# A delta-rule recurrence moved from VectorE's per-head lanes to TensorE maps of a block-diagonal state

## Chip, cores and metric

One Trainium2 chip, all 8 cores, one program on each. The time is device microseconds of the slowest core; lower is better. A core has TensorE (PE), VectorE (DVE), ScalarE (ACT), GpSimd (POOL) and SyncE (SP, which here only issues DMAs).

## The reference, cut to what matters

The model is four residual layers: a recurrent mixer, a feed-forward layer with attention and experts, a Fourier layer and the feed-forward layer again. Input is (2, 1024, 128), f32. Only the mixer is touched. With 16 heads of 8, per token and head:

```python
q = q * rsqrt(sum(q * q) + 1e-12); k = k * rsqrt(sum(k * k) + 1e-12)
def step(carry, x):
    vec, St = carry                       # St: (heads, 8, 8)
    ...                                   # vec: a rotation of 64 pairs, gated
    pred = einsum('bhij,bhi->bhj', St, kt)
    delta = vt - pred
    S_new = at * St + bt * (kt[..., :, None] * delta[..., None, :])
    read = einsum('bhij,bhi->bhj', S_new, qt)
    return (vec_new, S_new), (vec_new, read)
m = rmsnorm(reads, per head); vread = rmsnorm(vec_states)
out = (concat([m, vread]) @ W_out + b_out) * sigmoid(og)
```

`at` and `bt` are sigmoids of one number per head. `vec` is a second recurrence of the same layer, a linear one over pairs, which has its own tree of products.

## The kernel before, in words

Four cores share a batch entry and each of them computes the whole mixer of its 1024 tokens. Two layouts are used. In the *channel* layout the 128 partitions are the channels (16 heads x 8) and the tokens lie along the free axis. In the *lane* layout a partition is a segment and a head: 8 segments (`SEG`) of 128 tokens (`ST`) by 16 heads (`H`), and along the free axis lie 8 chunks (`NC`) of 16 tokens (`C`) with 8 numbers a token. There are 64 chunks in all (`CHUNKS`).

The work of the mixer, in order:

1. Projection and causal convolution of keys, queries and values on TensorE (`convolved`, L638), with ScalarE's Silu. SP carries each to lanes, eight DMAs each (L546).
2. Products of keys with keys and queries with keys inside a chunk (`pair_products`, L515, on VectorE and GpSimd), summed per head by TensorE (`head_sums`, L603). GpSimd makes the decays `GAM` (L1096, L1104). VectorE makes the tree's inputs (L905 to L914).
3. `solve` (L1018) works a unit triangle of 16x16 off every lane by forward steps, 15 of two instructions: for 8 columns that depend on the state (`ZW`, VectorE), for 3 of the value columns (`ZU`, VectorE), and for the other 5 (`ZP`, GpSimd).
4. TensorE copies keys and solved weights from lanes to all 128 partitions (head, column), half a segment at a time (`keys_to_banks` L651, `weights_to_banks` L655). On VectorE a chunk is four instructions that each need the one before (L962, L964, L965, L967): weights times state, sum with the solved values, keys times that, sum with the decayed state. ScalarE fills in one column of each sum (L833, L840). The state `S2` is 8 numbers on each of 128 partitions.
5. SP carries deltas and states to lanes again (L570, L578). For each of 16 token positions GpSimd and VectorE multiply and VectorE sums the reads (L1146, L985, L989).
6. Norm of the reads, DMAs back to channels (`reads_out` L582), projection with `W_out` (L744), gate and add (L1011, L1014). GpSimd does the tree for `vec` in between (`fold` L1037 to L1040, `unfold`), then the queries' rates (L1134) and the triangle `PA` (L1136).

Each engine runs its own instruction list in order, and semaphores order them; the order is written out by hand. The gate is a product with 128 rows (L703), to which a bias is added by one of 1 row (L705), for each of eight tiles in turn.

## Time and profile before

| what | value |
|---|---|
| median of 3 runs | 531.13 us (521.48 to 533.28) |
| the profiled execution | 520.64 us, span 518.8 us |
| end of the mixer in it | 249.0 us |
| DVE busy | 366.9 us (71%) |
| PE busy | 357.3 us (69%) |
| POOL busy | 239.9 us (46%) |
| ACT busy | 224.4 us (43%) |

Busy times are sums over the span of the slowest core. TensorE's matmuls are pipelined, and the profile models their ends, so records of two products in a row overlap; what a product costs in a stream is read from the distance of the starts. An f32 product is shown as two instructions, each with a weight load.

### The profile page before, as it was taken

The numbers are of one execution on the slowest core, as the hardware profiler recorded it, in microseconds if no ns is written. First come the engines' busy times: TensorE is split into PE (matmuls) and PEld (weight loads), VectorE is DVE, ScalarE is ACT, GpSimd is POOL, SyncE is SP. The second block draws the span as 40 slices with busy tenths as digits, with TensorE's granted clock in tenths as the row PEclk, the third lists the DMA queues.
The fourth block names the chain that finished last, engine by engine and source line by source line (L and its number), as shares of the span: only waits on it lengthen the run. The fifth ranks groups of instructions, "written<-read, shape, count | busy, mean of one in ns | idle before, by whom it ended". The sixth has DMA issues, their size and how long they took to land.

```text
span 518.8 us, 6037 instructions; the slowest of 8 cores (514.7 to 518.8 us)
## 1 busy us (share of the span) xinstructions
PE 357.3 (69%) x1946; PEld 188.0 (36%) x1946; DVE 366.9 (71%) x811; ACT 224.4 (43%) x444; POOL 239.9 (46%) x296
## 2 busy tenths in 40 slices
PE   0799998145776777002738899979999768538766
PEld 0346575011212237002412222225566356425455
DVE  3589999968888887997882984556633885722644
ACT  1263402223332332000657989986534423417842
POOL 2588999999789402850216944440000120205600
PEclk9999979655555555555956999999999779657969
DMA  7210200030070000001067500000000000353000
GB/s 173 66 42 7 64 14 1 0 40 1 3 213 10 14 9 8 0 0 40 0 211 219 142 2 1 1 0 1 0 2 1 0 1 0 102 146 109 3 0 10
DMA packets 27616, 21.51 MB, mean 41 GB/s; under 512 B 4754, under 2 KB 25922, under 8 KB 27586
## 3 DMA queue, kind: packets, MB, share of 16 engines
q1 hardware_dynamic: 26866, 20.84, 15.1%
q8 instruction: 15, 0.25, 0.2%
q10 hardware_dynamic: 720, 0.30, 0.2%
q14 instruction: 15, 0.12, 0.1%
HBM read 11.38 MB, written 6.34 MB: 34 GB/s over the span
## 4 chain that ended last, share of the span: by engine, by line
DVE 44%; PE 25%; ACT 11%; issue 9%; DMA 5%; SPq 2%; POOL 1%; ACTq 1%; POOLq 0%; DVEq 0%
ACT PX L1925 6%; PE PS L1770 4%; DVE D L964 4%; DVE S L967 4%; DVE P L965 4%; DVE P L962 4%; PE PS L1763 4%; DVE PS L1026 3%; DVE PRD L1025 3%; DVE DEN L2089 3%; PE PS L1789 3%; PE PS L1751 2%; DVE PRQ L985 2%; DMA about<-a_bout 2%; DVE PAIR L515 2%
## 5 line engine op out<-in xcount | busy, mean ns | idle before, releaser
L1925 ACT ACTIVATE PX<-PS 128x1024 f32<-128x1024 f32 (+3 forms) x112 | 85.5, 952 | 16.9 <-PE PS L1723 14.2
L651 PE MATMUL PS<-LQK,spread 32*128 32x512 f32 x32 | 33.1, 1135 | 43.2 <-DVE S L967 24.1
L1646 POOL TENSOR_TENSOR PX<-PX,maskf 128x256 f32<-128x256 f32 (+1 forms) x48 | 43.9, 938 | 34.8 <-ACT PX L1925 34.8
L1751 PE MATMUL PS<-PX,VA 128*32 128x512 f32 (+9 forms) x640 | 54.0, 433 | 4.8 <-POOL PX L1646 4.2
L1723 PE MATMUL PS<-QS,KS 64*128 64x512 bf16 (+9 forms) x320 | 37.8, 308 | 17.2 <-DMA QS<-qs_d 11.0
L840 ACT ACTIVATE P<-S,AC 128x8 f32<-128x8 f32 x64 | 19.7, 307 | 59.4 <-DVE S L967 59.4
L515 POOL TENSOR_TENSOR PAIR<-CY 128x512 f32<-128x512 f32 (+15 forms) x24 | 36.3, 1550 | 2.8 <-ACT CY L773 2.8
L1146 POOL TENSOR_TENSOR PRQ<-PA,DJ 128x64 f32<-128x64 f32 (+15 forms) x16 | 21.5, 1353 | 31.8 <-issue 27.4
L2089 DVE RECIPROCAL DEN<-DEN 128x512 f32<-128x512 f32 (+1 forms) x12 | 33.8, 2820 | 0.4
L1723 PEld LDWEIGHTS PS<-QS,KS 64*128 64x128 bf16 x320 | 12.0, 96 | 58.4 <-ACT PX L1925 33.4
L2088 DVE LOAD_MASK_SELECT DEN<-PS x12 | 0.2, 14 | 45.5 <-PE PS L1751 45.1
L651 PEld LDWEIGHTS PS<-LQK,spread 32*128 32x128 f32 x32 | 7.9, 306 | 67.4 <-DVE S L967 46.2
L1408 POOL TENSOR_TENSOR TKV<-QKF,VF 128x260 f32<-128x260 f32 x1 | 1.2, 1207 | 65.9 <-DVE QKF L1351 65.9
L744 PE MATMUL PS<-awout,RT 128*128 128x128 f32 x16 | 3.8, 431 | 39.6 <-DMA RT<-RO 39.6
L655 PE MATMUL PS<-WS,spread 32*128 32x512 f32 x32 | 30.3, 1056 | 0.0
L603 PE MATMUL PS<-PAIR,pick 128*128 128x336 f32 (+3 forms) x96 | 28.2, 455 | 0.0
L1646 POOL TENSOR_TENSOR PX<-PX,mask_own 128x128 f32<-128x128 f32 x32 | 14.5, 468 | 23.9 <-ACT PX L1925 23.2
L1763 PE MATMUL PS<-HT,fw 128*128 128x512 f32 (+1 forms) x54 | 23.3, 576 | 2.2 <-ACT HT L474 1.8
L638 PE MATMUL PS<-HT,CWT 128*128 128x512 f32 (+3 forms) x48 | 23.5, 646 | 0.7 <-ACT HT L474 0.7
L962 DVE TENSOR_TENSOR P<-PS,S 128x128 f32<-128x128 f32 x64 | 18.6, 291 | 6.9 <-PE PS L655 3.7
L1751 PEld LDWEIGHTS PS<-PX,VA 128*32 128x32 f32 x640 | 14.5, 112 | 22.3 <-POOL PX L1646 11.8
L2141 DVE SCALAR_TENSOR_TENSOR X<-PS,wts,X 128x96 f32<-128x96 f32 x32 | 9.5, 316 | 17.9 <-PE PS L1789 17.3
(319 smaller groups left out, 876.4 us busy)
## 6 DMA issues: line engine op xcount, KB each, us to landing
KS<-ks_d SPq DMA_DIRECT2D x16, 128.0 KB, 3.2
QS<-qs_d SPq DMA_DIRECT2D x16, 128.0 KB, 3.3
KS<-ks_d SPq DMA_DIRECT2D x8, 256.0 KB, 4.2
ks_d<-QP SPq DMA_DIRECT2D x4, 384.0 KB, 2.7
LQK<-CY SPq DMA_DIRECT2D x16, 64.0 KB, 2.6
ks_d<-QP SPq DMA_DIRECT2D x4, 256.0 KB, 2.9
fw<-f_w SPq DMA_DIRECT2D x1, 770.0 KB, 11.0
CBC<-a_conv SPq DMA_DIRECT2D x1, 768.0 KB, 7.1
```

Of the source, the lines that this page charges most:

```text
L515: last = eng.tensor_tensor(to[:, :, first[s]:first[s] + C - later], side[:, :, later:C], bcast(keys[:, :, s], 2, C - later), ALU.mult)
L603: last = pe.matmul(to, pick[:, P - H * (g + 1):2 * P - H * (g + 1)], src[:, g * width:(g + 1) * width], start=(g == 0), stop=(g == SEG - 1))
L638: last = pe.matmul(PS[:, k, skip:CH], CWT[:, 4 * n + j, :], HT[:, t + skip - back:t + CH - back], start=(j == 3), stop=True, skip_group_ch ...
L651: pe.matmul(PS[:, K_BANK[n % 2], :], to_lanes, KD[rows, :, t], start=True, stop=True)
L655: pe.matmul(PS[:, W_BANK[n % 2], :], to_lanes, WS[rows, t, :].rearrange("p t d -> p (t d)"), start=True, stop=True).then_inc(kw_full, 1)
L962: link(v.tensor_tensor(P1[:, n % 2, :, 0:HD], w2, bcast(S2[:, n], 1, C), ALU.mult))
L1646: pool.tensor_tensor(block, block, bcast(L.mask[:], 1, 2 * halves), ALU.mult).then_inc(L.probs_masked, 1)
L1723: last = pe.matmul(PS[:, 2 * (u % DEPTH) + side, at:at + w - c0], KS[g][rows, pair, kt * P:(kt + 1) * P], QS[g][rows, pair, qc * w + c0:(q ...
L1751: last = pe.matmul(PS[32 * h:32 * h + 32, SCORES_BANKS + it % 2, c0:w], VA[g][:, kt, h, :], px[:, i % 2, at:at + w - c0], start=(kt == 0), ...
L1763: last = pe.matmul(PS[:, bank + m, 0:w], fw[:, col + m * P:col + (m + 1) * P], HT[:, c * CH:c * CH + w], start=True, stop=True)
L1925: act.activation(tile(PX[u % PDEPTH][:]), tile(PS[:, k:k + 2, :]), ACT.Exp).then_inc(L.probs_ready, 1)
L2089: link(v.reciprocal(DEN[:, 0:w], DEN[:, 0:w]))
```

## The change

The state becomes a 128x128 matrix, rows (head, key column) and columns (head, value column), of which only the blocks of one head count. For each chunk TensorE makes the map that takes the state over it: `gram` is the product of decayed weights with solved keys, 24 rows (16 tokens and 8 rows that carry the chunk's decay), `inputs_to_chain` is solved keys with values, 16 rows, and `chain` applies the map to the state, 128 rows, onto the same PSUM bank. VectorE multiplies the result by `same_head` (1 inside a head's block) and writes one of three state buffers. `read` applies the state to 16 weights and 16 queries of the chunk, 32 columns. Per half segment (4 chunks) one more product with `back` puts the values into the bank, ScalarE copies it out, and VectorE multiplies it with a triangle `RB` that GpSimd has solved and sums it, in four pieces; from `READS_FROM` on one piece stands behind each chunk's mask. Only the keys are solved on VectorE, from the back of the chunk; the two value solves are gone, and GpSimd solves the 16x16 triangle of query-key products instead. Keys, weights and values reach (token, head) partitions by TensorE transposes (`turned`) and copies of ScalarE and VectorE. The reads are born in the channel layout; their norm is done with small products in three groups.

Also changed: the sums per head use 32 columns of weights in four column groups; the gate's bias is one product a bank, ahead of the others; the angle is projected before the keys, and its trigonometry and all key products are VectorE's, with the tree's inputs moved to chunks 10 to 24; the pair of DMAs for the tree and the later layers' weights (`w_sync`) change places in SP's queue; the vector part's scaling is ScalarE's and its adds GpSimd's.

```diff
-        K_BANK, W_BANK = (2, 3), (0, 1)
+        AHEAD = 5
+        READS_FROM = 36
+        PIECES = 4 * HALVES_N
+        VEC_PIECE = 46
...
-            sp.wait_ge(half_summed, 1)
-            sp.dma_start(VI[PAIRS_N:P, :], VE[0:PAIRS_N, :]).then_inc(first_state, 16)
+            sp.wait_ge(w0_ready, 1)
+            sp.wait_ge(pair_full, SSQ_FULL + 2)
+            for g in range(SEG):
+                sp.dma_start(QW[:, 0, g * ST:(g + 1) * ST], W0[g * H:(g + 1) * H]).then_inc(qw_loaded, 16)
             w_sync(sp)
...
+            sp.wait_ge(qd_ready, 1)
             for g in range(SEG):
-                sp.wait_ge(chunk_done, (g + 1) * NC)
...
+                sp.dma_start(QW[:, 1, g * ST:(g + 1) * ST], LQK[g * H:(g + 1) * H, 0]).then_inc(qw_loaded, 16)
+            sp.wait_ge(r_solved, 1)
+            sp.wait_ge(tree_in, 1)
+            for hs in range(3):
+                rates_in(sp, hs)
+            sp.wait_ge(half_summed, 1)
+            sp.dma_start(VI[PAIRS_N:P, :], VE[0:PAIRS_N, :]).then_inc(first_state, 16)
...
+            def head_sums(bank, src, width):
+
+                for e in range(2):
+                    of = pick[:, (1 - e) * H:(3 - e) * H]
+                    for r in range(SEG // 2):
+                        g = 2 * r + e
+                        last = pe.matmul(PS[2 * H * r:2 * H * (r + 1), bank, 0:width], of,
+                                         src[:, g * width:(g + 1) * width], start=(e == 0), stop=(e == 1))
...
+            def inputs_to_chain(n):
+
+                g, u, i, lanes = half_rows(n)
+                rows = slice(ROWS * i, ROWS * i + C)
+                return pe.matmul(PS[:, CHAIN_BANK[n % 2], 0:P], KT[rows, u, lanes].rearrange("p h d -> p (h d)"),
+                                 VT[rows, u, lanes].rearrange("p h d -> p (h d)"), start=True, stop=True,
+                                 skip_group_check=True)
+
+            def gram(n):
+
+                g, u, i, lanes = half_rows(n)
+                rows = slice(ROWS * i, ROWS * i + C + HD)
+                hs = n // HALF
+                if i == 0 and hs > 1:
+                    pe.wait_ge(g_moved, hs - 1)
+                at = PS[:, GRAM_BANK[hs % 2], i * P:(i + 1) * P] if hs else PS[:, GRAM_BANK[i % 2], i // 2 * P:(i // 2 + 1) * P]
+                if n > 1 and (hs == 0 or i):
+                    pe.wait_ge(g_full, n if hs else n - 1)
+                pe.matmul(at, WT[rows, u, lanes].rearrange("p h d -> p (h d)"),
+                          KT[rows, u, lanes].rearrange("p h d -> p (h d)"), start=True, stop=True).then_inc(g_full, 1)
+
+            def chain(n):
+
+                hs, i = divmod(n, HALF)
+                pe.wait_ge(state_ready, n + 1)
+                if i == 0 or n == 1:
+                    pe.wait_ge(g_moved, hs + 1)
+                pe.matmul(PS[:, CHAIN_BANK[n % 2], 0:P], MG[:, hs % 3, i], SB[:, n % 3], start=False, stop=True,
+                          skip_group_check=True).then_inc(chain_full, 1)
+
+            def read(n):
+
+                hs, i = divmod(n, HALF)
+                g, u, _, lanes = half_rows(n)
+                if i == 0:
+                    if hs > 1:
+                        pe.wait_ge(eq_moved, hs - 1)
+                    pe.matmul(PS[:, READ_BANK[hs % 2], 0:P], VT[:, u, lanes].rearrange("p h d -> p (h d)"),
+                              back[:].rearrange("p w c t -> p (w c t)"), start=True, stop=True)
+                to = PS[:, READ_BANK[hs % 2], 0:P].rearrange("p (w c t) -> p w c t", w=2, c=HALF)[:, :, i]
+                last = pe.matmul(to, SB[:, n % 3], QW[:, :, tokens(n)], start=False, stop=True, skip_group_check=True)
+                if i == HALF - 1:
+                    last.then_inc(eq_full, 1)
+
+            pe.wait_ge(kt_ready, 1)
+            pe.wait_ge(tokens_ready, 6)
+            pe.wait_ge(fw_ready, FW_READY)
+            inputs_to_chain(0).then_inc(chain_full, 1)
+            gram(0)
+            gram(1)
+            inputs_to_chain(1)
+            pe.wait_ge(lanes_clear, 4)
...
+            for n in range(1, CHUNKS):
+                if n < CHUNKS - 1:
+                    chain(n)
+                else:
+                    pe.wait_ge(state_ready, n + 1)
+                if n + 1 < CHUNKS - 1:
+                    inputs_to_chain(n + 1)
+                if n == 1:
+                    gram(AHEAD)
+                if n == 3:
+                    pe.wait_ge(tokens_ready, 2)
+                    pair_group_summed(2, True)
+                read(n)
+                if n + AHEAD < CHUNKS - 1:
+                    gram(n + AHEAD)
...
+            def reads_out(hs):
+
+                act.wait_ge(eq_full, hs + 1)
+                act.activation(QW[:, :, half_tokens(hs)],
+                               PS[:, READ_BANK[hs % 2], 0:P].rearrange("p (w t) -> p w t", w=2), ACT.Copy
+                               ).then_inc(eq_moved, 1)
+
+            def stage(hs):
+
+                act.wait_ge(eq_moved, hs + 1)
+                if hs > 1:
+                    act.wait_ge(prod_made, 2 * (hs - 1))
+                    act.wait_ge(reads_made, 2 * (hs - 1))
+                inter = QW[:, 1, half_tokens(hs)].rearrange("p (c t) -> p c t", t=C)
+                act.activation(PS[:, STAGE_BANK[hs % 2], 0:HALF * C], QW[:, 0, half_tokens(hs)], ACT.Copy)
+                act.activation(PRA[:, hs % 2, :, :, C // 2], inter[:, :, 0:C // 2], ACT.Copy)
+                act.activation(PRB[:, hs % 2, :, :, C], inter[:, :, C // 2:C], ACT.Copy).then_inc(staged, 1)
...
+                if k == VEC_PIECE + 2:
+                    act_sqrt(act, ask, vss[:])
+                    act.wait_ge(vec_rate, 1)
+                    act.wait_ge(a_full, F_VEC)
+                    for t in range(TILES):
+                        c, i = divmod(t, TPC)
+                        last = act.activation(OT[:, t], PS[:, VEC_BANK[c], i * P:(i + 1) * P], ACT.Copy,
+                                              scale=rrms[:, t:t + 1])
+                    last.then_inc(a_read, 1)
...
+            for s in range(C - 1, 0, -1):
+                pv = PRD[:, 0:NC * s * HD].rearrange("p (c t d) -> p c t d", c=NC, d=HD)
+                link(v.tensor_tensor(pv, bcast(LA[:, :, s, 0:s], 3, HD), bcast(z[:, :, s, :], 2, s), ALU.mult))
+                ins = v.tensor_tensor(z[:, :, 0:s, :], z[:, :, 0:s, :], pv, ALU.subtract)
+                if s > 1:
+                    link(ins)
+                else:
+                    ins.then_inc(k_solved, 1)
+                if s == 6:
+                    v.wait_ge(ones_set, 4)
+                    v.wait_ge(pair_full, SSQ_FULL + 1)
+                    decayed_pairs(0, True, PA, pa_copied)
+            v.wait_ge(pair_full, SSQ_FULL + 2)
+            decayed_pairs(1, True, PA, pa_copied)
+            w_center(v)
...
+            def read_piece(k):
+
+                hs, part = divmod(k, 4)
+                if part == 0:
+                    v.wait_ge(rb_loaded[hs % 3], 16 * (hs // 3 + 1))
+                    v.wait_ge(staged, hs + 1)
+                e = PS[:, STAGE_BANK[hs % 2], 0:HALF * C].rearrange("p (c s) -> p c s", s=C)
+                to = RT[:, half_tokens(hs)].rearrange("p (c t) -> p c t", t=C)
+                early, late = slice(0, C // 2), slice(C // 2, C)
+                if part == 0:
+                    v.tensor_tensor(PRA[:, hs % 2, :, :, early], RB[:, hs % 3, :, early, early],
+                                    bcast(e[:, :, early], 2, C // 2), ALU.mult).then_inc(prod_made, 1)
+                elif part == 1:
+                    v.tensor_tensor(PRB[:, hs % 2, :, :, 0:C], RB[:, hs % 3, :, late, :],
+                                    bcast(e, 2, C // 2), ALU.mult).then_inc(prod_made, 1)
+                elif part == 2:
+                    v.wait_ge(prod_made, 2 * hs + 1)
+                    v.tensor_reduce(to[:, :, early], PRA[:, hs % 2], AX.X, ALU.add).then_inc(reads_made, 1)
+                else:
+                    v.wait_ge(prod_made, 2 * hs + 2)
+                    v.tensor_reduce(to[:, :, late], PRB[:, hs % 2], AX.X, ALU.add).then_inc(reads_made, 1)
...
+            for n in range(READS_FROM + PIECES):
+                if n < CHUNKS - 1:
+                    v.wait_ge(chain_full, n + 1)
+                    v.tensor_tensor(SB[:, (n + 1) % 3], PS[:, CHAIN_BANK[n % 2], 0:P], same_head[:],
+                                    ALU.mult).then_inc(state_ready, 1)
+                if n == 5:
+                    v.wait_ge(pair_full, SSQ_FULL + 3)
+                if 5 <= n < 8:
+                    decayed_pairs(2, True, PA, pa_copied, slice(3 * (n - 5), 3 * (n - 4)))
+                if 10 <= n < 25:
+                    tree_input(n - 10)
+                k = n - READS_FROM
...
+        def solve_rates(eng, link, room, done):
+
+            for r in range(C - 1, 0, -1):
+                n = C - r
+                pv = room[:, 0:NC * n * r].rearrange("p (c t s) -> p c t s", c=NC, t=n)
+                link(eng.tensor_tensor(pv, bcast(PA[:, :, r:C, r], 3, r), bcast(LA[:, :, r, 0:r], 2, n), ALU.mult))
+                ins = eng.tensor_tensor(PA[:, :, r:C, 0:r], PA[:, :, r:C, 0:r], pv, ALU.subtract)
+                if r > 1:
...
-            for i in range(len(PAIR_GROUPS)):
-                pool.wait_ge(pair_full, 2 + i)
-                pair_products(pool, i, True, pool_prod)
+            pool.wait_ge(pair_full, 2)
+            pair_products(pool, 0, True, qk_prod)
             pool.wait_ge(root_k, 1)
             pool.wait_ge(lanes_loaded[2], 16 * SEG)
...
+            for i in range(1, len(PAIR_GROUPS)):
+                pool.wait_ge(pair_full, 2 + i)
+                pair_products(pool, i, True, qk_prod)
+            pool.wait_ge(lanes_loaded[0], 16 * SEG)
+            pool.tensor_tensor(QD, QD, bcast(GAM[:, :, 1:, 0], 3, HD), ALU.mult).then_inc(qd_ready, 1)
             pool.wait_ge(a_read, R_GATE)
+            pool.wait_ge(pa_copied, C)
             pool.wait_ge(la_ready, C - 1)
-            solve(pool, link, ZP, V_P, PRS, u_pool)
+            solve_rates(pool, link, PRS, r_solved)
```

## Rows read from the trace of the kernel before

**Rows 1.** The page's slices of 13.0 us each, granted TensorE clock in tenths.

```profile
PEclk9999979655555555555956999999999779657969
```

**Rows 2.** Table by stage: stretch, length, busy of the five engines, clock, DMA.

```profile
43.80:66.90 23.10, 23.10 (x85) 14.55 (x83) 22.71 (x16) 9.78 (x18) 22.48 (x15) 1.00 0.18 46
66.90:95.70 28.80, 21.33 (x72) 14.31 (x72) 27.76 (x48) 3.21 (x17) 27.78 (x24) 0.86 0.01 2
95.70:109.95 14.25, 2.04 (x2) 0.49 (x2) 13.19 (x34) 4.36 (x5) 12.84 (x20) 0.50 0.00 0
...
113.95:199.40 85.45, 61.30 (x98) 23.17 (x98) 75.54 (x256) 26.43 (x125) 54.61 (x90) 0.50 0.15 40
199.40:232.70 33.30, 4.75 (x26) 4.46 (x25) 30.23 (x35) 2.05 (x2) 21.48 (x16) 0.50 0.01 3
232.70:249.00 16.30, 4.58 (x20) 4.12 (x20) 13.21 (x14) 0.90 (x2) 0.00 (x0) 0.53 0.15 32
```

**Rows 3.** Timeline of VectorE in the recurrence: start, length, engine, line, operation.

```profile
115.28 0.29 DVE L962 TENSOR_TENSOR P<-PS,S 128x128 f32<-128x128 f32 x1
...
116.60 0.29 DVE L962 TENSOR_TENSOR P<-PS,S 128x128 f32<-128x128 f32 x1
...
199.09 0.30 DVE L967 TENSOR_REDUCE S<-P 128x8 f32<-128x136 f32 x1
```

**Rows 4.** Timeline of TensorE, gate products of 128 rows and of 1 row.

```profile
62.22 0.49 PE L703 MATMUL PS<-aw,HT 128*128 128x128 f32 x2
62.63 0.48 PE L705 MATMUL PS<-abog,ones 1*128 1x128 f32 x2
...
67.34 0.80 PE L703 MATMUL PS<-aw,HT 128*128 128x128 f32 x2
68.06 0.79 PE L705 MATMUL PS<-abog,ones 1*128 1x128 f32 x2
```

**Rows 5.** Table by stretch, TensorE alone: length, busy (count), clock, DMA.

```profile
64.00:66.00 2.00, 2.00 (x11) 1.00 0.37 98
...
67.00:68.00 1.00, 1.00 (x4) 0.50 0.00 0
...
198.00:200.00 2.00, 2.00 (x14) 0.50 0.00 0
...
248.00:250.00 2.00, 1.25 (x6) 1.00 0.00 0
...
452.00:454.00 2.00, 2.00 (x12) 0.50 0.74 252
```

**Rows 6.** Timeline of TensorE, stretches of alike f32 products.

```profile
32.96 2.05 PE L603 MATMUL PS<-CBC,pick 128*128 128x128 f32 x16
...
243.73 3.78 PE L744 MATMUL PS<-awout,RT 128*128 128x128 f32 x16 [39.58 <-DMA RT<-RO]
...
450.04 6.88 PE L1669 MATMUL PS<-sel,QKS 128*128 128x32 f32 x32
```

**Rows 7.** Timeline of GpSimd (POOL): last decays, pair products, first fold, queries.

```profile
48.46 4.47 POOL L1104 TENSOR_TENSOR GAM<-GAM,QF 128x2048 f32<-128x2048 f32 x1
52.89 25.76 POOL L515 TENSOR_TENSOR PAIR<-CY 128x1024 f32<-128x1024 f32 x16
...
107.80 3.89 POOL L1037 TENSOR_TENSOR TRA<-TRA 128x1536 f32<-128x1536 f32 x1
...
164.53 2.49 POOL L1134 TENSOR_TENSOR LQK<-LQK,QF 128x1024 f32<-128x1024 f32 x1
```

**Rows 8.** Timeline of SP's queue; then a DMA issue, us to landing.

```profile
59.42 5.41 SPq L546 DMA_DIRECT2D VD<-CY  x8
...
ks_d<-fill SPq DMA_DIRECT2D x1, 512.0 KB, 7.8
```

**Rows 9.** Groups by line, VectorE, the reads: busy us, mean ns of one, idle before.

```profile
L989 DVE TENSOR_REDUCE RO<-PRQ 128x64 f32<-128x576 f32 (+15 forms) x16 | 20.1, 1254 | 0.6
L985 DVE TENSOR_TENSOR PRQ<-PS,SJF 128x512 f32<-128x512 f32 x16 | 10.9, 682 | 0.0
```

More of the change, by code:

```diff
@@ L675, in a_tensor @@
+            pair(A_ANG, ANG_BANK)
             convolved(0)
[L676 removed]
+            for col, _ in PAIRS[1:3]:
                 pair(col)
@@ new lines, in decayed_pairs @@
+            def decayed_pairs(i, own, to, done, some=slice(None)):
+                first = pairs_of(PAIR_GROUPS[i], own)[0]
+                for s in PAIR_GROUPS[i][some]:
+                    later = s if own else s + 1
+                    if later < C:
+                        v.tensor_tensor(to[:, :, later:C, s], pair_sums(i, own)[:, :, first[s]:first[s] + C - later],
+                                        GAM[:, :, later + own:C + own, s + 1], ALU.mult).then_inc(done, 1)
+            v.wait_ge(gam_ready, 2)
@@ new lines, in tree_input @@
+            def tree_input(i):
+                row, j = divmod(i, 6)
+                first, second = TEMP
+                if row == 2:
+                    if j < 2:
+                        link(v.tensor_tensor(UEO[:, j], UEO[:, j], TRA[0][:, j, 2, :], ALU.mult))
+                    else:
+                        both = TRA[0][:, :, 2, :]
+                        v.tensor_tensor(both, both, UEO[:], ALU.subtract).then_inc(tree_in, 1)
+                    return
+                if j == 0:
+                    link(v.tensor_tensor(first, UEO[:, row], COS[:], ALU.mult))
+                elif j == 1:
+                    link(v.tensor_tensor(second, UEO[:, row], SIN[:], ALU.mult))
+                else:
+                    m = TRA[0][:, row, (j - 2) // 2, :]
+                    a, b = 2 * ((j - 2) // 2), 2 * ((j - 2) // 2) + 1
+                    one, by, two, by2 = ((first, wb[a], second, nwb[:, b:b + 1]) if row == 0 else
+                                         (second, wb[a], first, wb[b]))
+                    if j % 2 == 0:
+                        link(v.tensor_scalar(m, one, by, None, ALU.mult))
+                    else:
+                        link(v.scalar_tensor_tensor(out=m, in0=two, scalar=by2, in1=m, op0=ALU.mult, op1=ALU.add))
```

782 lines of the change are left out of this document (398 added, 384 removed).

## The prediction, made before the changed kernel was run

> **What bounds the kernel now.** I read four things, in this order. First, the slices of the page, for TensorE's granted clock [rows 1]: it is near its upper level at the start, falls to 0.5 for the middle of the first layer and comes back when the feed-forward part begins. Second, the table by stage [rows 2]: from the key solve at 66.90 us to the end of the layer at 249.00 us VectorE is busy for eight to nine tenths and more of every long stage, so that engine's queue sets the time: the solve for the weights, then the solve for the values (14.25 us), the recurrence over 64 chunks (85.45 us), the reads (33.30 us), the norm and projection (16.30 us). Third, the timeline of one chunk [rows 3]: the same instruction of two successive chunks starts at 115.28 and 116.60, a pitch of 1.32 us; the last one ends at 199.39. Four dependent VectorE instructions make that pitch, while TensorE is slow and mostly unhurried. Fourth, TensorE's own records, because the change hands it the recurrence.
>
> **What one chunk costs after.** VectorE keeps one instruction per chunk, the mask multiply that reads 128x128 from PSUM, of the form of [rows 3] (0.29 us). TensorE gets four products per chunk, in this order: `chain` (128 rows, 128 columns), `inputs_to_chain` (16 rows), `read` (128 rows, 32 columns), `gram` (24 rows). Each f32 product is two instructions in the trace: the 8 products of L744 are 16 records. Eight instructions a chunk, then.
>
> Their price depends on two things, and both have a row. The first is what stands beside them. Alike products run back to back: 16 in 2.05 us at the upper clock, 16 in 3.78 us at the lower, that is about 0.12 and 0.225 us each once the last one's latency is taken off [rows 6]. The gate products of before instead alternate 128 rows (L703) and 1 row (L705), and a pair of instructions takes 62.63 - 62.22 = 0.41 us at the upper clock and 68.06 - 67.34 = 0.72 us at the lower [rows 4], against 0.24 and 0.45 for alike ones. The next weight load is not seen under the running product when the number of rows changes. `chain`, `inputs_to_chain`, `read`, `gram` change it four times a chunk. A 32-column product of 128 weights costs 6.88/32 = 0.21 us an instruction, hardly less than 128 columns [rows 6], since its weight load sets it; with the change of rows (0.72 - 0.45 = 0.27, about half of it already in a load) I take 0.57 for the `read` pair.
>
> The second is the clock. In the alternating stretch TensorE was busy without a gap and the granted clock fell from 1.00 to 0.50, that is from 2.4 to 1.2 GHz [rows 5]. Likewise it was busy all the time in the 64-row products around 199 us and in the 32-column ones around 453 us, and stayed at 0.50; it stood at 1.00 from 248 us, behind the sixteen 128-row, 128-column ones of L744 [rows 5, 6]. The chunk's mix is the three poor kinds with one good one, and it starts after a stretch in which TensorE mostly waits. So I take 1.2 GHz throughout. The Trainium skill (TensorE: Matmul & The Clock Gate, Why this matters for your kernels) advises keeping TensorE continuously busy to reach the full clock; by that rule alone the recurrence would run at 2.4 GHz, which is my third case below. The rows of the alternating stretch disagree with the rule in this plain form.
>
> At 1.2 GHz a chunk is 3 x 0.72 + 0.57 = 2.73 us, and a 128-column product per four chunks (`back`) adds 0.11: **2.84 us**. The loop from `chain` over the mask back to `chain` is shorter (0.29 for the mask, about 0.8 for an isolated pair, 0.2 of semaphores) and hides under the other three products, so TensorE is the bound. 63 chunks give 179 us, less about 1 for the last ones without `gram`. The bounds of a chunk are 1.1 us (the dependent loop alone) and 3.1 us.
>
> **What else moves.** The start. VectorE loses the value solve (14.25 us) and puts the tree's inputs (most of 23.10 us [rows 2]) into chunks 10 to 24, where 2.8 us of TensorE cover up to 2.5 us of them. Its key solve could end near 76 us, as it starts about 16 us earlier and is as long, and the turned keys be there near 83. But the first `read` also waits for the decayed queries, which come off GpSimd. There: decays finished at about 48.5 instead of 52.9 [rows 7], `W0` 2.5 (priced like L1134), the first pair products 8.5 (a third of 25.76), to 59.5. Then a wait for the values, whose eight transfers keep SP busy to 64.8 [rows 8] and should land some 2 us later, less 2 for the earlier start: 65. `VX` 2.5, the other products 17.2, the queries 2.5: 87. Then eight transfers of 0.68 us issue and 2.6 landing, behind the later weights, which were moved ahead of them in SP's queue with two fills that took up to 7.8 us to land [rows 8]: 3 more. The recurrence starts at 98 instead of 113.95: **-16 us** (-24 to -8).
>
> The recurrence: 178 instead of 85.45: **+92 us**.
>
> The tail. One of 64 read pieces is done per chunk from chunk 36, so 27 of them lie inside the recurrence and cost nothing while TensorE needs 2.8 us; 36 or 37 are left. A half segment's four are two multiplies of 256 and 512 elements and two sums of 288 and 544: 0.42, 0.68, 0.45 and 0.72 by L985 and L989 [rows 9], 2.3 with 0.1 of gaps: nine of them are 22 us. Small rate and norm operations add 3. The piece at `VEC_PIECE` waits for the sums of squares, and ScalarE then holds later stagings until the vector products are there, 64 small products of nearly 0.2 us each at the lower clock [rows 5], about half of it covered: 6. The last group's norm, spread, projection and add: 5. Together 36 instead of 33.30 + 16.30: **-14 us** (-20 to -6). The tree on GpSimd (56 us from 107.80 [rows 7]) starts near 165 and ends near 221, under the recurrence.
>
> The sum is 520.64 - 16 + 92 - 14 = **583 us** against the profiled execution (span 518.8). The median of the runs shown is 531.13, ten above that execution; the sum goes by the execution, and a median after may stand some ten higher too.
>
> **The rivals.**
> *The change of rows costs nothing* in this mix, at 1.2 GHz. For it: these products differ from the gate's in their row groups and targets. Against: all repeats of that stretch show the same pitch. Then 3 x 0.45 + 0.42 + 0.11 = 1.88 us a chunk, 118 us: 520.64 - 16 + 33 - 14 = 524, no change. This is also the point from which it decides: above 1.9 us a chunk the change loses.
> *The clock rises and stays up.* For it: TensorE has no gap, and a quarter of the work is 128x128. Against: [rows 5]. With the change of rows a chunk is 3 x 0.41 + 0.30 + 0.06 = 1.6 us, 100 us in all: 520.64 - 16 + 15 - 14 = 506, with a tail a few us shorter 500 to 506, faster.
> *Clock up and loads hidden.* A chunk is then the dependent loop, 1.1 us, and the recurrence 69 us. Now GpSimd binds: its triangle solve waits for step 7 and lasts some 30 us, the tree 56 more, so that the squares come near 192 and the layer ends at 212 instead of 249: 484.
> **Chances.** Forecast 0.57, no cost of changing rows 0.13, upper clock with that cost 0.14, upper clock and hidden loads 0.16. The forecast's own range is 560 to 606 (a chunk 2.6 to 3.1 us, the start and tail bounds). The range that holds 8 in 10 reaches down over the second and third cases, 500 to 606, and leaves out the last. A measurement of this kernel tells about 2% from no change: 0.30 faster, 0.13 within, 0.57 slower.
>
> **What would show it.** The mask multiplies (VectorE, PSUM in, 128x128) start 2.8 us apart, a granted clock of 0.50 from about 98 to 276 us, TensorE busy all through, VectorE busy in under half of it until chunk 36. It is wrong if the pitch is below 1.9 us, if the clock reads 1.00 there, if the next weight load starts while the product before it runs, or if VectorE or a transfer ends the waits of `chain`.

## The result, and the profile after

The changed kernel takes 592.9 us (median of four runs) where the kernel before takes 526.4 beside it: a ratio of 1.137, 95% interval 1.133 to 1.140, slower. Both kernels also have slower executions, in which the cores of one die or both show a lower clock (601.9 us after, 531.1 and 533.3 before); the ratio leaves them out and compares 592.6 with 521.6. Its profiled execution took 590.79 us with a span of 588.1 on core 2; the sum of the prediction, 583, was made for such an execution.

From its page: TensorE's granted clock in 40 slices of 14.7 us.

```profile
PEclk9998765555555555555557669799999988955969
```

The table by stage, with the columns of [rows 2]:

```profile
79.00:90.00 11.00, 0.16 (x4) 0.00 (x0) 0.73 (x2) 0.62 (x1) 0.00 (x0) 0.63 0.86 224
90.00:267.00 177.00, 176.03 (x543) 129.59 (x544) 43.13 (x114) 16.84 (x55) 83.60 (x120) 0.50 0.24 27
267.00:312.00 45.00, 29.91 (x134) 27.60 (x134) 23.71 (x51) 11.94 (x45) 4.71 (x2) 0.50 0.63 82
312.00:588.00 276.00, 211.69 (x1528) 111.39 (x1528) 161.46 (x353) 163.42 (x251) 71.64 (x97) 0.86 0.16 45
```

In the recurrence TensorE is busy for 176.03 of 177 us at a clock of 0.50, and VectorE for 43 of them: the places of [rows 2] have been exchanged, where VectorE had 75.54 of 85.45. The loss is that row, 177 instead of 85.45: the start and the tail became shorter, and the later layers take 276.0 us on this core instead of 269.8.

One chunk, TensorE with its weight loads (PEld) and VectorE's mask:

```profile
180.88 0.50 PEld L755 LDWEIGHTS PS<-SB,MG 128*128 128x128 f32 x2 [0.22 <-issue]
180.89 0.80 PE L755 MATMUL PS<-SB,MG 128*128 128x128 f32 x2
...
181.61 0.50 PEld L732 LDWEIGHTS PS<-VT,KT 16*128 16x128 f32 x2 [0.22 <-issue]
181.61 0.79 PE L732 MATMUL PS<-VT,KT 16*128 16x128 f32 x2
181.72 0.29 DVE L1193 TENSOR_TENSOR SB<-PS,same_head 128x128 f32<-128x128 f32 x1 [2.44 <-PE PS L755]
...
182.33 0.50 PEld L768 LDWEIGHTS PS<-QW,SB 128*128 128x128 f32 x2 [0.23 <-issue]
182.33 0.64 PE L768 MATMUL PS<-QW,SB 128*128 128x32 f32 x2
...
182.90 0.79 PE L746 MATMUL PS<-KT,WT 24*128 24x128 f32 x2
...
183.62 0.80 PE L755 MATMUL PS<-SB,MG 128*128 128x128 f32 x2
```

From product to product it is 0.72, 0.72, 0.57 and 0.72 us, and from `chain` to `chain` 2.73. Each weight load starts with its own product and not under the one before; VectorE waits 2.44 us for `chain`. Every fourth step holds `back` and takes 3.16.

The start: TensorE's last product ahead of the recurrence starts at 78.89, VectorE's mask of chunk 0 at 79.46, then TensorE stands still.

```profile
78.89 0.27 PE L732 MATMUL PS<-VT,KT 16*128 16x128 f32 x1
90.07 0.76 PE L765 MATMUL PS<-back,VT 128*128 128x128 f32 x2 [10.91 <-issue]
```

GpSimd's later pair products and the queries, and SP's issues: of the values (first), of a fill and of the queries:

```profile
51.30 5.57 SPq L576 DMA_DIRECT2D VD<-CY  x8
...
61.14 13.21 POOL L534 TENSOR_TENSOR PAIR<-CY 128x832 f32<-128x832 f32 x13
74.31 2.71 POOL L1344 TENSOR_TENSOR LQK<-LQK,GAM 128x1024 f32<-128x1024 f32 x1
...
79.87 0.58 SPq L587 DMA_DIRECT2D ks_d<-fill  x1
80.50 7.70 SPq L591 DMA_DIRECT2D QW<-LQK  x8
```

The tail, from the end of the last mask (266.43 + 0.29) to the sum that ends the layer (311.38 + 0.69), is 45.4 us. VectorE's three longest waits in it:

```profile
274.31 0.55 DVE L1182 RECIPROCAL RCP<-ROOT 128x64 f32<-128x64 f32 x1 [3.40 <-ACT ROOT L1008]
...
286.70 0.17 DVE L1211 COPY vss<-PS 128x8 f32<-128x8 f32 x1 [3.56 <-PE PS L858]
...
296.20 0.42 DVE L1167 TENSOR_TENSOR PRA<-RB,PS 128x256 f32<-128x256 f32 x1 [6.53 <-ACT PRB L992]
```

Core 2 is the slowest core of this execution, and two of its stages are not the others'. Its first read starts at 90.07, that of the other seven at 91.4 to 95.5; its later layers take 276.0 us, those of the others 268.5 to 271.2. The tail is 45.4 us on every core. Core 3 shows the chunk at both clocks: behind step 3, which holds the last group of head sums (eight products of 360 columns), TensorE comes up for one chunk and falls back, without a gap between its products.

```profile
103.18 2.63 PE L631 MATMUL PS<-PAIR,pick 128*32 128x360 f32 x16
...
106.75 0.49 PE L755 MATMUL PS<-SB,MG 128*128 128x128 f32 x2
107.17 0.48 PE L732 MATMUL PS<-VT,KT 16*128 16x128 f32 x2
...
110.40 0.80 PE L755 MATMUL PS<-SB,MG 128*128 128x128 f32 x2
```

The pair from `chain` to `inputs_to_chain` takes 0.42 us there, and 0.72 again from 110.40 on.

### The profile page after: what moved, and what is told of

Read it like the earlier page. It is cut to its first block, busy times and chain, and to the rows that moved or that the text cites. A ratio compares the mean times of both kernels' runs of the same rounds, so it can differ in the third digit from the quotient of the medians.

```text
span 588.1 us, 6839 instructions; the slowest of 8 cores (582.6 to 588.1 us)
## 1 busy us (share of the span) xinstructions
PE 474.7 (81%) x2502; PEld 299.5 (51%) x2502; DVE 286.7 (49%) x639; ACT 230.1 (39%) x408; POOL 215.6 (37%) x288
## 4 chain that ended last, share of the span: by engine, by line
PE 57%; DVE 16%; ACT 11%; issue 6%; DMA 4%; POOL 3%; SPq 2%; POOLq 0%; ACTq 0%; DVEq 0%
PE PS L732 8%; PE PS L755 8%; PE PS L746 7%; ACT PX L2144 5%; PE PS L768 5%; PE PS L1989 4%; PE PS L1970 3%; PE PS L1982 3%; PE PS L2008 2%; DVE DEN L2308 2%; PE PS L765 2%; DVE PS L1111 2%; PE PS L1942 2%; DVE PRD L1110 2%; DMA about<-a_bout 1%
## 5 line engine op out<-in xcount | busy, mean ns | idle before, releaser
L1193 DVE TENSOR_TENSOR SB<-PS,same_head 128x128 f32<-128x128 f32 x63 | 18.4, 292 | 144.0 <-PE PS L755 144.0
L755 PE MATMUL PS<-SB,MG 128*128 128x128 f32 x124 | 49.2, 501 | 0.0
L732 PE MATMUL PS<-VT,KT 16*128 16x128 f32 x126 | 49.0, 491 | 0.0
L746 PE MATMUL PS<-KT,WT 24*128 24x128 f32 x126 | 48.2, 491 | 0.8 <-ACT MG L974 0.8
L768 PEld LDWEIGHTS PS<-QW,SB 128*128 128x128 f32 x128 | 32.8, 316 | 11.5 <-issue 11.2
L768 PE MATMUL PS<-QW,SB 128*128 128x32 f32 x128 | 37.9, 390 | 0.1
L732 PEld LDWEIGHTS PS<-VT,KT 16*128 16x128 f32 x126 | 30.9, 304 | 14.0 <-issue 14.0
L755 PEld LDWEIGHTS PS<-SB,MG 128*128 128x128 f32 x124 | 31.2, 312 | 13.0 <-issue 13.0
L746 PEld LDWEIGHTS PS<-KT,WT 24*128 24x128 f32 x126 | 30.4, 304 | 4.8 <-ACT MG L974 1.1
L1241 POOL TENSOR_TENSOR XL<-PA,LA 128x120 f32<-128x120 f32 (+7 forms) x15 | 14.2, 946 | 38.3 <-issue 37.2
```

The costliest lines, as they stand in the source:

```text
L732: return pe.matmul(PS[:, CHAIN_BANK[n % 2], 0:P], KT[rows, u, lanes].rearrange("p h d -> p (h d)"), VT[rows, u, lanes].rearrange("p h d -> ...
L746: pe.matmul(at, WT[rows, u, lanes].rearrange("p h d -> p (h d)"), KT[rows, u, lanes].rearrange("p h d -> p (h d)"), start=True, stop=True) ...
L755: pe.matmul(PS[:, CHAIN_BANK[n % 2], 0:P], MG[:, hs % 3, i], SB[:, n % 3], start=False, stop=True, skip_group_check=True).then_inc(chain_f ...
L768: last = pe.matmul(to, SB[:, n % 3], QW[:, :, tokens(n)], start=False, stop=True, skip_group_check=True)
L1193: v.tensor_tensor(SB[:, (n + 1) % 3], PS[:, CHAIN_BANK[n % 2], 0:P], same_head[:], ALU.mult).then_inc(state_ready, 1)
```

## The experiments

Times are medians with the ratio to the kernel before, run beside them on the same chip (medians of before: 521.3, 519.5 and 520.4 us in the three sets). To compare a version with the changed kernel, compare ratios: that one stands at 1.137. Pitches and fences are of the slowest core of the profiled execution. "Pitch" is the distance between two masks of VectorE. "Narrow" products are those of 16 and 24 rows.

**The change of rows, by order.** In TensorE's loop:

```diff
                 chain(n)
+                read(n)
                 inputs_to_chain(n + 1)
-                read(n)
                 gram(n + AHEAD)
```

> The changed kernel with one edit: in each chunk read is issued right behind chain, so that the 128-row products stand together and the 16-row and 24-row ones (same row group) stand together. Two changes of the number of rows a chunk instead of four. My theory (a change exposes the next weight load, 0.27 us at the low clock): the pitch of the mask multiplies in steps with all four products falls from 2.73 to about 2.3 us, the recurrence by 27 us, the clock stays 0.50, the profiled execution near 564 us. Rival (a narrow product costs 0.72 us whatever stands beside it): pitch and time unchanged.

Measured: 556.7 us, ratio 1.068 (1.063 to 1.074). Pitch 2.14, 2.57 with `back`, clock 0.50: a larger gain than the theory had (pitch 2.3, 564 us).

```profile
182.71 0.80 PE L755 MATMUL PS<-SB,MG 128*128 128x128 f32 x2
183.30 0.47 PE L768 MATMUL PS<-QW,SB 128*128 128x32 f32 x2
183.70 0.79 PE L732 MATMUL PS<-VT,KT 16*128 16x128 f32 x2
184.29 0.63 PE L746 MATMUL PS<-KT,WT 24*128 24x128 f32 x2
184.85 0.80 PE L755 MATMUL PS<-SB,MG 128*128 128x128 f32 x2
```

The same eight instructions take 0.59 us less, two changes of rows fewer, about 0.3 us each. The products are the same; only their neighbours changed. The weight load of `read` now starts at 183.09, under `chain`; that of `gram` at 184.08, under `inputs_to_chain`, which lies in the same row group. So 24 rows behind 16 rows is no change in this sense; a change is one between 128 rows and a narrow product.

**The narrow products in different row groups.** On top of the run above:

```diff
-        AHEAD = 5
+        AHEAD = 6
```

(and step 1 computes the gram of chunk 5 as well as that of 6). The inputs of chunk n+1 and the gram of chunk n+6 then use rows that lie 32 or 96 partitions apart; with 5 they were the same.

> As e1_order, and AHEAD 6 for 5, so that inputs_to_chain and gram, which stand together, use different groups of 32 rows. If products of different row groups overlap, the two pairs take about 0.8 us in place of 1.17, the pitch is about 2.0 us and the profiled execution near 540 us. Rival: they do not overlap, and it is as e1_order, 564 us.

Measured: 536.0 us, ratio 1.029 (1.023 to 1.036). Pitch 1.72, 2.15 with `back`, still 0.50; 2.0 and 540 us had been expected.

```profile
183.02 0.47 PE L768 MATMUL PS<-QW,SB 128*128 128x32 f32 x2
183.43 0.58 PE L732 MATMUL PS<-VT,KT 16*128 16x128 f32 x1
183.43 0.58 PE L746 MATMUL PS<-KT,WT 24*128 24x128 f32 x1
183.80 0.42 PE L732 MATMUL PS<-VT,KT 16*128 16x128 f32 x1
183.81 0.42 PE L746 MATMUL PS<-KT,WT 24*128 24x128 f32 x1
184.16 0.80 PE L755 MATMUL PS<-SB,MG 128*128 128x128 f32 x2
```

L732 and L746 start together. Both are done in 0.73 us, where they took 1.15 one behind the other. Two edits of the order bring back 57 us of the changed kernel's time (profiled executions, 590.79 to 533.67), with the clock untouched.

**The clock: all products over 128 rows.**

```diff
-                rows = slice(ROWS * i, ROWS * i + C)
+                rows = slice(0, P)
...
-                rows = slice(ROWS * i, ROWS * i + C + HD)
+                rows = slice(0, P)
```

> The changed kernel with gram and inputs_to_chain over all 128 rows in place of 24 and 16, original order; the maps then sum four chunks and the output is not the reference's. No change of rows is left and every product but read is 128x128. My theory of the clock (the mix of narrow products holds it down): it goes to 1.00 inside the recurrence, and the pitch to the dependent loop, 1.1 to 1.3 us; the profiled execution near 490 us. Rival (the clock stays low for another reason, the waits before the recurrence for instance): 0.50 and 4 products of 0.45 us, pitch 1.9, near 535 us.

Measured in one execution: 510.4 us, 20 us over the theory and 25 under the rival. **The same with exact results:** ScalarE writes the keys four times, each copy multiplied by a column that is 1 in the rows of one chunk and 0 in the others, and both products read this copy over 128 rows.

```diff
+                for i in range(HALF):
+                    last = act.activation(KM[:, hs % 3, i], KT[:, u, lanes].rearrange("p h d -> p (h d)"), ACT.Copy,
+                                          scale=rowmask[:, i:i + 1])
...
-                return pe.matmul(PS[:, CHAIN_BANK[n % 2], 0:P], KT[rows, u, lanes]..., VT[rows, u, lanes]...
+                return pe.matmul(PS[:, CHAIN_BANK[n % 2], 0:P], KM[:, n // HALF % 3, i], VT[:, u, lanes]...
...
-                pe.matmul(at, WT[rows, u, lanes]..., KT[rows, u, lanes]...
+                pe.matmul(at, WT[:, u, lanes]..., KM[:, hs % 3, i]...
```

> A version of e3_rows128 that computes the reference: ScalarE writes, per half segment, four copies of the solved keys each with only one chunk's rows kept (four multiplies of 128 columns by a 0/1 column), and gram and inputs_to_chain run over 128 rows with these. Start about 1 us later; theory: clock 1.00 in the recurrence, pitch 1.1 to 1.3 us where neither the tree's inputs nor the triangle bind, then GpSimd's triangle and tree (30 and 56 us) bind and the layer ends near 222 us: 495 to 500 us, faster than the kernel before. Rival: the clock stays 0.50: pitch 1.9, 535 us.

Measured: 509.7 us, ratio 0.977 (0.973 to 0.981): 2.3% under the kernel before, where 495 to 500 us had been expected. The table of this version:

```profile
100.00:135.00 35.00, 31.42 (x241) 27.75 (x241) 25.46 (x51) 13.46 (x40) 25.03 (x22) 0.97 0.00 1
135.00:177.00 42.00, 35.23 (x282) 33.85 (x280) 21.90 (x60) 18.02 (x67) 36.18 (x47) 0.92 0.75 99
177.00:237.00 60.00, 30.62 (x139) 28.14 (x139) 25.06 (x55) 12.05 (x45) 29.71 (x55) 0.53 0.50 72
```

The clock is 0.92 to 0.97 in the recurrence, the pitch 0.89 where nothing else is in the way, so the last mask starts at 177.31 instead of 266.43. TensorE does more (most of the rows it multiplies hold zeros) and has gaps, and is granted more: in the changed kernel it is busy without a gap and gets 0.50. It isn't the zeros as such: in the run without the mask all rows hold data, and it takes the same time. The lower level also shows here, behind a wait: at 149.65, after a wait of 5.08 us, `chain` to `chain` is 1.87 and 1.71 us with the same 128-row products, until 153.23. (VectorE stood there for the first load of the solved triangle, 5.87 us.)

```profile
149.65 0.80 PE L757 MATMUL PS<-SB,MG 128*128 128x128 f32 x2 [5.08 <-DVE SB L1214]
...
151.52 0.63 PE L757 MATMUL PS<-SB,MG 128*128 128x128 f32 x2
...
153.23 0.42 PE L757 MATMUL PS<-SB,MG 128*128 128x128 f32 x2
```

So 128-row products at 1.2 GHz give a chunk of 1.71 us, and 2.4 GHz gives 0.89. Of the 1.84 us between the changed kernel's step and 0.89, 1.02 is rows and order and 0.82 the clock. That the time stayed above the theory has three causes in the trace: steps of 1.0 to 2.0 us up to chunk 25, where VectorE has other work, the wait above, and a tail of 59.0 us instead of 45.4, in which GpSimd's last product and sum start at 220.40.

**One of the two narrow products at a time.** First `gram` alone over 128 rows:

> The changed kernel with `gram` alone over all 128 rows (24 before); the other chunks' rows then enter its sums, so the output is another one. Two of the four changes of rows in a chunk are left (into and out of the inputs' product). Theory A: the clock answers to the narrow products, and one narrow one of four is too few to hold it down: 2.4 GHz and a pitch of 1.1 to 1.5 us, the time 500 to 520. Theory B: any narrow product in the mix holds it at 1.2 GHz: pitch 2.2 to 2.3 us as in the run with the read behind the chain, the time 555 to 560.

Then the inputs alone:

> The changed kernel with the chain's inputs alone over all 128 rows (16 before), output another one again; `gram` keeps its 24 rows, between the read and the next chain. Theory A: as with `gram` alone, the upper clock and 1.1 to 1.5 us a chunk, the time 500 to 520. Theory B: 1.2 GHz and 2.2 to 2.3 us, the time 555 to 560. If one of the two single edits raises the clock and the other does not, it is not the count of narrow products.

Measured in two executions each: 565 us with `gram` wide (theory B had 555 to 560), 555 with the inputs wide. On the slowest cores the clock was 0.50 and the pitch 2.30 and 2.14 until the last `gram`: theory B. But the cores differed. With `gram` wide, cores 1, 4, 5, 6 and 7 came up behind step 3, which holds the long products of the head sums, and fell back after 3 to 22 chunks. Core 6 was up the longest:

```profile
110.00:140.00 30.00, 29.54 (x175) 23.70 (x173) 21.49 (x39) 4.97 (x11) 27.19 (x24) 0.94 0.00 1
150.00:220.00 70.00, 70.00 (x248) 56.98 (x248) 20.18 (x54) 9.54 (x39) 49.32 (x88) 0.50 0.54 61
```

It is the same code in both stretches; the pitch is 1.28 and then 2.30. No core that had fallen came back while `gram` ran. Why core 1 fell after three chunks and core 6 after 22, with the same instructions, stays open. With the inputs wide it was alike: cores 0, 1, 4 and 5 came up behind step 3 for 15 to 20 chunks, at a pitch of 1.20, and fell back to 2.14; the other four stayed down.

The end of that run shows the other direction. `gram` stops five chunks before the rest, and with the inputs wide no narrow product is left then. On every core TensorE stood at 0.50 before that; on seven of the eight it then came up before the last mask, here on the slowest core, where it had no gap in its work:

```profile
229.54 0.79 PE L746 MATMUL PS<-KT,WT 24*128 24x128 f32 x2
...
234.55 0.77 PE L755 MATMUL PS<-SB,MG 128*128 128x128 f32 x2
...
235.73 0.47 PE L755 MATMUL PS<-SB,MG 128*128 128x128 f32 x2
```

With `gram` wide the narrow inputs run on to the end, and the clock stays at 0.50.

These runs do not separate two things: each version that stayed at 0.50 has narrow products and also the changes of rows that come with them. That few rows alone go with the lower clock is argued from products outside the chunk, 64-row ones one behind the other at 0.50 [rows 5].

**SP's queue.** In the changed kernel, the queries' eight DMAs put ahead of the weights' and the fills:

```diff
+            sp.wait_ge(qd_ready, 1)
+            for g in range(SEG):
+                sp.dma_start(QW[:, 1, g * ST:(g + 1) * ST], LQK[g * H:(g + 1) * H, 0])...
             w_sync(sp)
             ... the two fills
-            sp.wait_ge(qd_ready, 1)
-            ... the same loop
```

> The changed kernel, with the queries' eight DMAs of SP put ahead of the weights' ten and the two fills (until now behind them). Theory A: TensorE's wait of 11.2 us ahead of the first read (78.9 to 90.1) is SP's queue: the queries are ready at 77.0, eight issues of 0.63 us and a landing of 2.6 us give a first read near 84.7, 5 us earlier, and the time is 587 to 588. Rival B: the landing of the queries' DMAs is bound by their own transfers, not by the order of issue: the eight issues took 7.7 us in a row before; the first read comes at 87 to 88, 2 to 3 us earlier, the time 590.

Measured: 582.6 us, ratio 1.120 (1.117 to 1.122), 1.5% under the changed kernel by the ratios. The start in the trace:

```profile
79.17 5.05 SPq L585 DMA_DIRECT2D QW<-LQK  x8
...
86.11 0.77 PE L765 MATMUL PS<-back,VT 128*128 128x128 f32 x2 [6.65 <-issue]
```

The eight issues take 5.05 us instead of 7.70, and the first read follows the queries by 7 us (79.1 to 86.1) instead of 13 (77.0 to 90.1): 6 us on the slowest cores. Over all eight cores the first read starts at 85.8 in the mean instead of 93.2, 7.4 us earlier. Theory A named the place; it had 5 us and a time of 587 to 588.

**ScalarE's vector tiles.** In the changed kernel, their wait and eight copies moved behind the last staging (`LATE_TILES` is 58):

```diff
                 if k == VEC_PIECE + 2:
                     act_sqrt(act, ask, vss[:])
+                if k == LATE_TILES:
                     act.wait_ge(vec_rate, 1)
                     act.wait_ge(a_full, F_VEC)
```

> The changed kernel, with ScalarE's copies of the vector tiles (8, with their wait for TensorE's 32 vector products) moved from piece 48 to behind the last staging (piece 58). Theory A: the single stall of 6.5 us of VectorE in the tail is ScalarE standing in that wait while VectorE wants the next staging; it goes, and the tail (last mask to the last sum of the layer, 45.4 us) becomes 39 to 41, the time 587 to 588. Rival B: GpSimd's two products and the sum behind those copies then end last, or the norm products on TensorE at the low clock do, and the tail keeps 44 to 45 us, the time 591 to 593.

Measured: 587.2 us, ratio 1.129 (1.126 to 1.132). The tail is 42.2 us (271.18 to 313.36) instead of 45.4. The stall of 6.53 is gone, and two others stand instead:

```profile
295.68 0.42 DVE L1169 TENSOR_TENSOR PRA<-RB,PS 128x256 f32<-128x256 f32 x1 [1.55 <-DMA RB<-PA]
...
300.80 0.42 DVE L1169 TENSOR_TENSOR PRA<-RB,PS 128x256 f32<-128x256 f32 x1 [3.11 <-DMA RB<-PA]
```

The loads of the solved triangle (512 KB each, 6.9 us to landing), until then hidden by the stall, come next. The gain of 3.2 us is a little over half of the 4 to 6 expected: between A and B.

**The third group of head sums.** In the changed kernel, taken out of step 3 into TensorE's wait ahead of the first read; VectorE's nine copies of it together behind its first mask.

> The changed kernel, with the last group of head sums taken out of step 3 of the recurrence and put into TensorE's wait ahead of the first read; VectorE's nine copies of them come together behind its first mask. Theory A: the step that took 5.29 us takes the pitch of the others, 2.84, nothing else moves on the path, and the time falls by 2.4 us to 590. Rival B: the nine copies on VectorE hold the first masks by what was gained: no change. On GpSimd the triangle solve starts near 85 instead of 114 in both.

Measured: 588.5 us, ratio 1.129 (1.126 to 1.133). Step 3 has the pitch of the others; GpSimd's triangle solve starts at 84.26 instead of 114.25. Theory A by the trace: the recurrence from the second mask on is 169.7 us instead of 172.3. The ratio moved by 0.6%, and the two intervals touch.

**The same on the version with masked keys,** with the tree's inputs from step 2 on:

```diff
-                if 10 <= n < 25:
-                    tree_input(n - 10)
+                if 2 <= n < 17:
+                    tree_input(n - 2)
```

> The kernel with masked keys over all 128 rows (509.7 us), with the last group of head sums and its copies ahead of the recurrence as in the run above, and the fifteen inputs of the tree from step 2 on instead of step 10. Theory A: what ends its attention at 236.7 is GpSimd's line (triangle solve from 108.3, tree, squares' input at 205); the solve starts near 85, so the line ends 20 us or more earlier and the tail falls back on VectorE's pieces: layer ends 212 to 217, time 485 to 490. Rival B: the tail is bound by TensorE's f32 products at the low clock and by the loads of the solved triangle that ScalarE issues in its own order: the layer ends 225 to 230, time 498 to 503.

Measured: 489.7 us, ratio 0.942 (0.939 to 0.945). The layer ends at 216.3 instead of 236.6, 20 us earlier as GpSimd's line does. GpSimd's triangle solve starts at 88.40 instead of 108.32, and its last product and sum at 200.09 instead of 220.40. So at the upper clock GpSimd is the bound that the prediction's last rival named. The move of the head sums is worth 2 to 4 us at a pitch of 2.84; at a pitch near 1 it is worth 20 together with the earlier tree inputs, and no run takes these two apart.

**All of them together,** and the triangle's loads all issued by SP, the read pieces from step 26 on instead of 36, and VectorE's wait for the squares at piece 56 instead of 46 (the norm groups and ScalarE's tiles move with them, and GpSimd issues the one DMA of the tree's state itself):

> The version with masked keys and early head sums (489.7 us), and with it: the queries' DMAs ahead of the weights', ScalarE's vector tiles behind the last staging, the loads of the solved triangle all issued by SP, the read pieces from step 26 on instead of 36, VectorE's wait for the squares at piece 56 instead of 46. Theory A: VectorE then waits for nothing long, GpSimd's line (squares' input near 183, then squares, tiles, its last two operations of 2.35 us each) ends last: the layer ends 205 to 208 instead of 216.5, the time 478 to 482. Rival B: the norms and projections on TensorE, now all behind the vector tiles, follow one another at the low clock: end 212 to 216, time 485 to 490.

Measured: 486.4 us, ratio 0.935 (0.932 to 0.938), the fastest version. It gained 3 us where 8 to 12 were expected, as rival B had it. The layer ends at 215.8 on the slowest core (206.8 to 215.8 over the eight, 211.4 to 216.3 in the run before); there VectorE's last sums wait for GpSimd's line:

```profile
186.00 1.89 POOL L1383 TENSOR_TENSOR XL<-TRV 128x1024 f32<-128x1024 f32 x1
...
207.12 2.34 POOL L1387 TENSOR_TENSOR XL<-XL,SQ 128x1024 f32<-128x1024 f32 x1 [14.51 <-ACT XL L1065]
209.54 2.34 POOL L1388 TENSOR_TENSOR X<-X,XL 128x1024 f32<-128x1024 f32 x1
```

Between the first and the second of these lie TensorE's 32 sums of squares (6.16 us) and 32 vector products (6.50), at a clock that has fallen again behind a wait of 7.62 us. The pieces from step 26 also came too early: VectorE stood 7.79 us there for the first load of the triangle. Theory A named the line and missed its size twice: the squares' input came at 187.9 and not at 183, and ScalarE's copies stood behind the root of the second norm group, about 4 us.

## Why the prediction was right, and where its terms were off

The forecast held: slower, 590.8 against a sum of 583.

**The chunk.** 2.84 us forecast, 2.84 measured as the mean over `back` (2.73, 3.16 every fourth), from 90.07 to 266.7: 176.7 against 178. The four prices, 0.72 three times and 0.57, came out to the hundredth. The alternating rows of [rows 4] were the right ones to read, though one of their products has 1 row and none of the chunk's has: what counts is the change between 128 rows and a narrow product. The Trainium skill (TensorEngine Tiling (Array Packing), Key Properties) says that changing the tiling mode drains TensorE. The weight loads that start only with their own product, and the 0.3 us that an order with two changes fewer gives back for each, agree with it. The same section says that different tiles load and multiply in parallel; the run with `AHEAD` 6 agrees, 0.73 us for two products instead of 1.15.

**The clock.** 0.50 from 90 to 267 us on the profiled core, as forecast; core 3 came up once, for about one chunk, and fell back. TensorE was busy for 176.03 of 177 us at 0.50. The advice that the prediction takes from the Trainium skill (TensorE: Matmul & The Clock Gate, Why this matters for your kernels), to keep TensorE busy continuously, did not bring the full clock in this kernel: the trace disagrees with it. What the prediction argued from rows alone (the chunk's mix holds the clock down) is shown by the 128-row runs, where it rose to 0.92 and over. One narrow product in four was enough to hold it down or bring it down, on all cores in the end; whether it is the few rows or the change of rows that does it was not taken apart.

**The rivals.** *The change of rows costs nothing* is refuted, with its price of 1.88 us: a chunk with no change of rows takes 1.71 at 1.2 GHz, but the chunk as ordered takes 2.73. *The clock rises and stays up* came true only with other products; its price for the same ones did show, on core 3, where the one chunk at the upper clock takes 1.81 us with `back` (1.6 forecast, with a quarter of `back`). *Clock up and loads hidden* forecast a pitch of 1.1 us, 69 us of recurrence, GpSimd as bound and 484 in all: with 128 rows the pitch is 0.89 to 1.12, GpSimd is the bound, and 509.7 became 489.7 when its line started earlier. What it missed is the first 25 steps, in which VectorE's other work (triangle copies, tree inputs) makes the step up to 2 us, and the wait for the first load of the triangle.

**The start: -24 instead of -16** (90.07 against 98; at the edge of the bound of -24). The queries ended at 77.0 instead of 87, and two terms of GpSimd's line make that up. The larger one is the values: SP issued their eight transfers from 51.30 and not from 59.42, so they were there at 58.8; the prediction had 65, and took 2 us for the earlier start where it was 8. The other is the later pair products, 17.2 us by [rows 7], where they took 13.21. Then SP's queue cost 13 us from the queries to the first read instead of 11. The sum's error of the GpSimd line is 10, the start's 8.

The pair products were not all faster. The short ones take the same time in both kernels (384 elements: 948 ns before, 942 after), but some of the longer ones do not (us, mean ns):

```profile
L515 POOL TENSOR_TENSOR PAIR<-CY 128x512 f32<-128x512 f32 x1 | 2.9, 2895 | 0.0
...
L534 POOL TENSOR_TENSOR PAIR<-CY 128x512 f32<-128x512 f32 x1 | 1.2, 1169 | 0.0
```

The slow ones of before (512 and 448 elements 1.5 to 1.7 us longer, 704 and 640 some 0.95) lie between about 63 and 75 us, where VectorE multiplies and subtracts tiles of SBUF with each other (L913, L914, L926, L928); the one of 576 elements between them, beside L922, which reads PSUM, takes 1.29 us as after (1.30). In the changed kernel VectorE is busy beside the later products too, with the key solve, whose multiplies read one side from PSUM, and none of them is slow; the one slow product there (960 elements, 3.54 us) lies beside L1104, a multiply of two SBUF tiles. So it is what VectorE does beside GpSimd that goes with the difference, and not that VectorE has less to do. No run was made to test it.

**The tail: -4 instead of -14** (45.4 us against 36; before 49.6), outside the bounds of -20 to -6. The steps that failed: "norm operations add 3" left out TensorE's norm products, whose 3.40 and 2.43 us VectorE waits, at the lower clock; and the 6 us for the squares and the vector tiles were 3.56 + 6.53. The read pieces themselves were cheaper than their term, 1.91 us for four (267.62 to 269.53) where 2.3 to 2.4 had been taken. Moving the tiles gave back 3.2 us and brought up the triangle's loads, which the sum had at nothing. The waits of over 0.7 us in the tail add up to 20.7 us, in a stage that the prediction had taken as VectorE's work but for 6 us.

**The later layers: 276.0 instead of 269.8**, not predicted. Of this, 2.6 us is seen: the first eight products of the next layer take 5.42 us at a clock that is still low, 2.85 before. The rest is this core's: in the same execution the other seven take 268.5 to 271.2 (before 265.9 to 269.8 over the eight), and 268 to 275 in the other profiles, with the same code. What lengthens them is open.

The forecast's own range, 560 to 606, is narrower than its bounds make it: with a chunk of 2.6 or 3.1 us and the start and the tail at their ends, the sum comes to 554 or 615. The measured time lies inside either. The errors, -8 in the start, -1 in the recurrence, +10 in the tail and +6 behind it, leave 7 of the 8 us between the sum and the profiled execution; the last is what lies around the span (2.7 us against 1.8). That the total came within 8 us is in part luck: the start and the tail were missed in opposite directions, and the profiled core had both the earliest start and the longest later layers of the eight.

## What to carry to other kernels

Price a TensorE product by its neighbours: here the next weight load wasn't hidden wherever 128 rows and a narrow product followed each other, at about 0.3 us a change. Group the 128-row products and the narrow ones, put narrow ones that stand together into different row groups, and try filling narrow ones up to 128 rows with zeros if the clock stands at its lower level, because a busy TensorE is no sign of a fast one. When a stage gets shorter, look at once at the engine that had all the time in the world: an earlier start of GpSimd's solve was worth nearly nothing at first, and 20 us (with the tree's inputs moved as well) once the recurrence was short.

## What the hardware showed that was not expected

- A chunk whose products are padded with zeros to 128 rows takes half the time of one with narrow products in their best order (0.89 instead of 1.72 us). At the lower clock the two are alike (1.71 and 1.72): the gain is the clock, which goes from 0.50 to 0.92 and over.
- Two narrow f32 products in different row groups run at the same time: 0.73 us for the pair of them.
- The same instructions ran at both levels within one execution, and not on the same cores: with `gram` wide the upper clock on core 6 up to chunk 26 (a pitch of 1.28 us where VectorE has nothing else), then 2.30, and 2.30 from the start on core 2.
- GpSimd products of equal shape took 1.17 us beside VectorE's solve and 2.90 beside VectorE's multiplies of two SBUF tiles.
- Eight DMA issues of one queue took 7.70 us with two fills of 512 KB in flight and 5.05 without them.
